# Start-up of a fused attention and mixture-of-experts kernel: transposes, context copies, one load and its statistics reordered

### Which function is being tuned?

```python
# x: (32, 128, 128)  itok: (128,)  ctx: (32, 128, 128)
def xattn(x, layer_idx, weight):
    w = weight[layer_idx]                       # one 128x128 matrix for each position s
    return jnp.einsum('bsd,sod->bso', x, w)

def ffn(x):                                     # E = 15 experts, K = 3, H = D = 128
    xt = x.reshape(n, d)
    shared = relu(xt @ sW1 + sb1) @ sW2 + sb2
    probs = softmax(xt @ router_W + router_b)
    top_p, top_i = top_k(probs, 3)
    cw = zeros((n, E)).at[arange(n)[:, None], top_i].set(top_p)
    h = relu(einsum('nd,edh->neh', xt, eW1) + eb1)
    ye = einsum('neh,ehd->ned', h, eW2) + eb2
    return shared + einsum('ned,ne->nd', ye, cw)

x = x + tanh(g_xattn[0]) * xattn(layernorm(x), itok, ctx)
x = x + tanh(g_ffn[0]) * ffn(layernorm(x))
```

### Which lines change?

In the part ahead of the loop TensorE's work on w1's low parts is split: `sum_w1(1)` now stands between the two halves of `transpose_first`, and its second product behind the second half. GpSimd copies the last four of chunk 1's sixteen context matrices; SyncE gathers the first twelve, and loads chunk 2's x ahead of them instead of behind. VectorE makes chunk 2's first statistics and means around `copy_parts_first` instead of at steps 5 and 6 of chunk 0, GpSimd's `rsqrt1(2)` moves from step 7 to 3, `norm1(2)` from 8 to 7, and its transposes from step 11 to 10.

```diff
--- before.py
+++ after.py
@@ -39,7 +39,7 @@
 
     AB_1 = dict(add=2, stats2=3, rsqrt2=4, norm2=5, transpose2=8, hi=7, lo=8, router=9, logits=9, exps=9, top3=9,
                 sums=10, gates=10, transpose3=12, copy3=12)
-    A_2 = dict(stats1=5, means1=6, rsqrt1=7, norm1=8, transpose1=11, copy1=10, cross=12, add=13, stats2=14, rsqrt2=15)
+    A_2 = dict(rsqrt1=3, norm1=7, transpose1=10, copy1=10, cross=12, add=13, stats2=14, rsqrt2=15)
     AB_2 = dict(norm2=1, transpose2=4, hi=3, lo=4, router=6, logits=6, exps=6, top3=7, sums=8, gates=9, transpose3=11,
                 copy3=10)
     A_3 = dict(stats1=0, means1=1, rsqrt1=2, norm1=3, transpose1=6, copy1=5, cross=7, add=8, stats2=9, rsqrt2=11,
@@ -67,6 +67,8 @@
 
 
     PICK_ACT = 10
+
+    PICK_POOL = 12
 
 
     CTX_PIECES = [8, 8, 8, 4, 4]
@@ -196,9 +198,9 @@
          scales_ready) = (sem(n) for n in
             ("ident_made", "neg_ident_made", "zeros_set", "fillers_set", "selector_made", "idx_step", "idx_ready", "router_padded",
              "router_split", "scales_ready"))
-        (ctx_transposed, ctx_copied_act, ctx_copied_dve, picked_act, picked_dve, w1_hi_made, w2_hi_made, w1_lo_summed, w1_lo_act,
+        (ctx_transposed, ctx_copied_act, ctx_copied_dve, picked_act, picked_dve, picked_pool, w1_hi_made, w2_hi_made, w1_lo_summed, w1_lo_act,
          w1_lo_pool, w2_lo_dve, w2_lo_pool) = (sem(n) for n in
-            ("ctx_transposed", "ctx_copied_act", "ctx_copied_dve", "picked_act", "picked_dve", "w1_hi_made", "w2_hi_made",
+            ("ctx_transposed", "ctx_copied_act", "ctx_copied_dve", "picked_act", "picked_dve", "picked_pool", "w1_hi_made", "w2_hi_made",
              "w1_lo_summed", "w1_lo_act", "w1_lo_pool", "w2_lo_dve", "w2_lo_pool"))
         (biases_transposed, biases_copied, off_summed, off_hi, off_parts, off_transposed, off_ready) = (
             sem(n) for n in ("biases_transposed", "biases_copied", "off_summed", "off_hi", "off_parts",
@@ -333,9 +335,9 @@
             sp.dma_start(w2_raw[:, 1:8, :], eW2[0:7].rearrange("e h d -> h e d")).then_inc(w2_loaded[0], 16)
             sp.dma_start(w2_raw[:, 8:NE, :], eW2[7:E].rearrange("e h d -> h e d")).then_inc(w2_loaded[1], 16)
             sp.wait_ge(idx_ready, 1)
-            gather(1)
+            load_x(sp, 2)
+            gather(1, range(0, PICK_POOL))
             write_gates(0)
-            load_x(sp, 2)
 
             sp.wait_ge(ctx_transposed, CTX_BANKS)
             spread_gates(0, range(DIRECT, len(GROUP)))
@@ -442,11 +444,27 @@
                 pool.tensor_tensor(t_lo[n][:, :], t[n], t_hi[n][:, :].bitcast(F32),
                                    ALU.subtract).then_inc(t_lo_made_pool, 1)
 
+            pool.wait_ge(idx_ready, 1)
+            at = nc.values_load_multi_w_load_instructions(
+                idx[0:1, POS + PICK_POOL:2 * POS], engines=(pool.engine,), min_val=0, max_val=NMAT - 1,
+                skip_runtime_bounds_check_because="brought into range on the chip")[1]
+
+            def pick(own):
+                pool.wait_ge(ctx_copied_act, CTX_COPIES_ACT)
+                pool.wait_ge(ctx_copied_dve, CTX_COPIES_DVE)
+                for n in own:
+                    pool.tensor_copy(ctx_of_pos[1][:, n, :],
+                                     ctxT[:, bass.ds(at[n - PICK_POOL], 1), :].rearrange("p a o -> p (a o)"))\
+                        .then_inc(picked_pool, 1)
+
             rsqrt1(0)
+            pool.wait_ge(picked_dve, TILES)
+            pick(range(PICK_POOL, PICK_POOL + 2))
             rsqrt_first(0)
             rsqrt_first(1)
 
             pool.wait_ge(first_normed, 2)
+            pick(range(PICK_POOL + 2, POS))
             lo_w1(0)
             rsqrt1(1)
             pool.wait_ge(gates_done, 1)
@@ -519,10 +537,11 @@
 
                 pe.wait_ge(xnT_copied, c + 1)
                 if c == 1:
-                    pe.wait_ge(ctx_gathered[1], 16 * POS)
+                    pe.wait_ge(ctx_gathered[1], 16 * PICK_POOL)
+                    pe.wait_ge(picked_pool, POS - PICK_POOL)
                     pe.wait_ge(direct_copied_dve, 1)
                 else:
-                    pe.wait_ge(ctx_gathered[c % 2], 16 * POS * ((c + 1) // 2))
+                    pe.wait_ge(ctx_gathered[c % 2], 16 * (POS * ((c + 1) // 2) - (POS - PICK_POOL) * (c % 2)))
                     pe.wait_ge(x1_ready, c - 1)
                 if c == 2:
                     pe.wait_ge(off_ready, 1)
@@ -712,16 +731,19 @@
 
             W1_LO_BANK = [z[3], att_bank]
 
-            def sum_lo_w1(n):
-
+
+            def sum_w1(n):
                 a, b = W1_LO_PE[n]
                 if n == 0:
                     pe.wait_ge(w1_loaded[0], 32)
-                    pe.wait_ge(neg_ident_made, 1)
                 else:
                     pe.wait_ge(first_added, 1)
                 nc.tensor.matmul(W1_LO_BANK[n][:, :], ident[:, :], w1_raw[:, a:b, :].rearrange("p e h -> p (e h)"),
                                  start=True, stop=False)
+
+            def take_w1_hi(n):
+                a, b = W1_LO_PE[n]
+                pe.wait_ge(neg_ident_made, 1)
                 pe.wait_ge(w1_hi_made, n + 1)
                 nc.tensor.matmul(W1_LO_BANK[n][:, :], neg_ident[:, :], w1_hi[:, a:b, :].rearrange("p e h -> p (e h)"),
                                  start=False, stop=True).then_inc(w1_lo_summed, 1)
@@ -738,15 +760,16 @@
                 transpose_ctx(m)
             cross_first(0)
             cross_first(1)
-            sum_lo_w1(0)
+            sum_w1(0)
+            take_w1_hi(0)
             pe.wait_ge(biases_loaded, 64)
             nc.tensor.transpose(BIAS_BANK[:, 0:NE], b1rows[:, :], ident[0:NE, 0:NE]).then_inc(biases_transposed, 1)
+            keep_awake(4, z[1])
+            transpose_first(0)
+            sum_w1(1)
+            transpose_first(1)
+            take_w1_hi(1)
             keep_awake(2, z[1])
-            sum_lo_w1(1)
-            transpose_first(0)
-            keep_awake(5, z[1])
-            transpose_first(1)
-            keep_awake(3, z[1])
             first_two()
             first(0, 2)
             first(0, 3)
@@ -1274,7 +1297,10 @@
             top_three(0)
             sum_exps(0)
             gates(0)
+            stats1(2, range(0, 2))
             copy_parts_first()
+            stats1(2, range(2, 4))
+            means1(2)
             dve.wait_ge(ctx_transposed, CTX_BANKS)
             copy_spread(0)
 
```

### What does the profiler show before the change?

How to read it: one execution, slowest core, us unless ns; L and a number is a source line. 1 busy time by engine, 2 the same in 40 slices (tenths; PEclk the granted TensorE clock), 3 DMA queues, 4 the chain that set the end, 5 groups by cost and what they waited for, 6 DMA issues and landing times.

```text
span 244.9 us, 4806 instructions
## 1 busy us (share of the span) xinstructions
PE 234.6 (96%) x1343; PEld 187.3 (76%) x1343; DVE 185.7 (76%) x528; ACT 139.8 (57%) x268; POOL 161.1 (66%) x178
## 2 busy tenths in 40 slices
PE   7879999899999999999999999999999999999993
PEld 7737688578878878788778887888878878887881
DVE  3678798987889499977897689967897698745561
ACT  1486857466846873469427762579346645554431
POOL 3223857688985947596748866696459764897740
PEclk9999999999999999999999999999999999999999
DMA  6993497439773699459715952395017801880101
GB/s 191 287 312 109 123 375 224 129 95 351 225 245 88 172 388 313 115 192 385 242 55 181 415 186 63 97 388 212 3 48 289 349 7 49 276 367 0 46 1 43
DMA packets 30684, 46.74 MB, mean 191 GB/s; under 512 B 4393, under 2 KB 23114, under 8 KB 28610
## 3 DMA queue, kind: packets, MB, share of 16 engines
q1 hardware_dynamic: 30080, 46.17, 56.1%
q10 hardware_dynamic: 578, 0.26, 0.5%
HBM read 36.73 MB, written 2.34 MB: 160 GB/s over the span
## 4 chain that ended last, share of the span: by engine, by line
PE 70%; SPq 10%; DVE 7%; issue 4%; ACT 3%; DMA 2%; POOL 2%; DVEq 0%; POOLq 0%; ACTq 0%
PE z L615 9%; PE y_bank L647 9%; PE y_bank L645 9%; PE y_bank L646 9%; PE z L617 9%; PE z L616 9%; SPq L291 8%; PE y_bank L711 2%; PE att_bank L533 2%; DMA gates_all<-gates_scratch 2%; DVE t_all L1197 2%; PE att_bank L591 1%; PE flip_bank L495 1%; PE small_bank L677 1%; PE flip_bank L553 1%
## 5 line engine op out<-in xcount | busy, mean ns | idle before, releaser
L442 POOL TENSOR_TENSOR t_lo<-t_all,t_hi 128x512 fp32r<-128x512 f32 x97 | 127.0, 1320 | 49.0 <-ACT t_hi L911 48.4
L911 ACT ACTIVATE t_hi<-t_all 128x512 fp32r<-128x512 f32 x128 | 79.0, 627 | 73.4 <-DVE t_all L1197 71.9
L1197 DVE SCALAR_TENSOR_TENSOR t_all<-z,neg_b1T,gates_all 128x512 f32<-128x512 f32 x120 | 87.6, 744 | 24.5 <-PE z L617 15.0
L615 PE MATMUL z<-x_hi,w_hi 128*128 128x512 f32 x126 | 53.0, 421 | 0.2 <-ACT t_all L901 0.2
L647 PE MATMUL y_bank<-t_lo,w_hi 128*128 128x512 f32 x128 | 50.6, 395 | 0.0
L645 PE MATMUL y_bank<-t_hi,w_hi 128*128 128x512 f32 x128 | 50.5, 395 | 0.0
L646 PE MATMUL y_bank<-t_hi,w_lo 128*128 128x512 f32 x128 | 50.5, 395 | 0.0
L617 PE MATMUL z<-x_hi,w_lo 128*128 128x512 f32 x126 | 49.8, 395 | 0.0
L616 PE MATMUL z<-x_lo,w_hi 128*128 128x512 f32 x126 | 49.6, 393 | 0.0
L1206 DVE TENSOR_TENSOR t_lo<-t_all,t_hi 128x512 fp32r<-128x512 f32 x31 | 26.7, 861 | 9.1 <-ACT t_hi L911 9.1
L645 PEld LDWEIGHTS y_bank<-t_hi,w_hi 128*128 128x128 f32 x128 | 24.1, 188 | 5.8 <-ACT gates_all L886 0.4
(11 more groups left out here) (165 smaller groups left out, 267.0 us busy)
## 6 DMA issues: line engine op xcount, KB each, us to landing
gates_all<-gates_scratch SPq DMA_DIRECT2D x16, 1024.0 KB, 7.2
ctx_of_pos<-ctxT SPq DMA_DIRECT2D x112, 64.0 KB, 2.4
gates_all<-gates_scratch SPq DMA_DIRECT2D x14, 512.0 KB, 5.0
gates_all<-gates_scratch SPq DMA_DIRECT2D x8, 768.0 KB, 8.6
x_sb<-in_x SPq DMA_DIRECT2D x30, 64.0 KB, 2.1
out_dram<-out_sb SPq DMA_DIRECT2D x28, 64.0 KB, 1.7
gates_all<-in_ctx SPq DMA_DIRECT2D x3, 512.0 KB, 6.3
gates_all<-in_ctx SPq DMA_DIRECT2D x2, 256.0 KB, 7.8
```

The source lines that it names most:

```text
L442: pool.tensor_tensor(t_lo[n][:, :], t[n], t_hi[n][:, :].bitcast(F32), ALU.subtract).then_inc(t_lo_made_pool, 1)
L615: nc.tensor.matmul(zu, w1_hi[:, u, :], x2_hi[p][:, :], start=True, stop=False)
L911: nc.scalar.activation(t_hi[n][:, :], t[n], ACT.Copy).then_inc(t_hi_made, 1)
L1197: nc.vector.scalar_tensor_tensor(t[n], z[u % Z_BANKS][:, :], neg_b1T[:, u:u + 1], gates_all[:, u - 1, :], ALU.max, ALU.mult).then_inc(t_re ...
```

### How fast was the old version?

| | |
|---|---|
| time, median of 3 runs | 246.62 us (246.26 to 248.16) |
| the profiled execution's own time, and its span | 246.72 us, span 244.9 us |
| TensorE (PE) busy | 234.6 us, 96% |
| VectorE (DVE) busy | 185.7 us, 76% |
| GpSimd (POOL) busy | 161.1 us, 66% |
| ScalarE (ACT) busy | 139.8 us, 57% |
| granted TensorE clock | full in all 40 slices |
| context gathers by SyncE | 112 of 64 KB, 2.4 us from issue to landing |

### Faster or slower?

Change in run time: +1.2%.

The changed kernel took 250.37 us (median of 4 executions, 250.05 to 250.53) against 247.39 us for the kernel before in the same comparison: ratio 1.0118, 95% interval 1.0087 to 1.0150. It is slower by 2.98 us. When it was timed again in 12 executions, beside 17 of the kernel before, the ratio was 1.0040, interval 1.0010 to 1.0069; how often TensorE's clock fell is part of why these two differ, and the rest stays open.

A forecast was written before the change was run, and what follows sets the result against it. TensorE bounds the kernel from about 53 us, so only the first 50 us count: 0.6 less 0.15 less 0.25 is 0.2 us, plus 0.3 for VectorE's lighter steps, 0.5 of 246.62; forecast 246.1 us, range 244.6 to 247.5.

The forecast's parts named there:

- Where TensorE is the bound: From about 53 us TensorE is busy throughout with unchanged work; the change can only bring forward when that steady state begins.
- The front: Ahead of the loop: second half's transposes at about 19.0 instead of 19.60 us; router, gates, chunk 1's cross product 0.6 us earlier.
- the statistics in front of it: VectorE before copying the first gate row: two of chunk 2's statistics plus means, 0.81 us in 0.72 idle, cost 0.1 to 0.2.
- the chain on GpSimd: Chunk 2's rsqrt at step 3, ahead of chunk 1's second: 2.07 us against 1.82 idle, costing 0.25 us to chunk 1's router.
- VectorE's lighter steps: Chunk 0's steps 5 and 6: some 1.25 us of VectorE's work leaves, credited with 0.3 us of gain.
- the next anchor: Chunk 1's second norm, whose statistics stand ahead of step 5, so lighter steps 5 and 6 buy little.
- The rival that was named: Gathers and GpSimd's copies late for chunk 1's cross product, slowing VectorE: first chunk 1 us later, 247.6 us; no separate chance.

### Why was the prediction wrong?

**The main cause.** The change moved chunk 2's rsqrt on GpSimd from step 7 to step 3 of chunk 0, ahead of the one that chunk 1's second norm needs. This norm, and the transposes that wait for it at step 8, came 1.00 us later (39.01 to 40.01 us), and TensorE stood 1.82 us instead of 0.55. Behind that stand its granted clock fell from 2.4 to 1.2 GHz for 6.8 us, and the way to chunk 2's cross product took 11.87 us instead of 10.19. These two, 2.7 us, are most of the 3.3 us by which the span grew. In three executions in which TensorE's clock stayed full behind the late transposes, the same way took 10.04 us: in the changed kernel timed again (a stand of 1.38 us), in the changed kernel with TensorE's former order ahead of the loop (1.84 us), and in the changed kernel with 14 useless transposes put into the stand. This last one, with the chain as late as ever, took 247.47 us, ratio 1.0000 to the kernel before. With chunk 2's chain at step 5, behind the other, the kernel took 247.93 us, ratio 1.0004. The intervals of these two ratios end at 1.0026 and 1.0030, far under the 1.0118 of the first comparison, but they overlap with that of the ratio 1.0040 of the later one. And a chain of four small operations that nobody reads, put into the kernel before at the same place, made that one take 250.19 us, ratio 1.0125 (1.0041 to 1.0208, four executions).

**Where TensorE is the bound.** The prediction said that TensorE is busy in the whole of every stretch from 53 us on, and that the change acts only on when this begins. That held in its main part: 2.7 of the 3.3 us of the longer span were there at chunk 2's cross product (49.20 against 51.88 us). It missed 0.73 us: chunk 1's gates came so late that SyncE's gathers for chunk 3 were issued until 70.11 instead of 66.64 us, and the cross product of chunk 3 waited for them at 71.53 us.

**The front.** It was to come 0.6 us earlier, and chunk 1's cross product with it. The second half's transposes came 0.28 us earlier (19.60 to 19.32 us). Part of the difference is of that execution: the norm that they need ended 0.20 us later, at 19.06 instead of 18.86 us. At the first gate row 0.26 us were left, with the statistics in front of it costing almost nothing, less than the 0.1 to 0.2 us put down for them. In another profiled execution of the changed kernel the first gate row came 0.81 us earlier, and there chunk 1's cross product waited 0.95 us for SyncE's gathers and began at 28.16 us, against 28.28 in the kernel before. So this step failed as well: twelve gathers behind the load of x are issued until 26.6 to 26.8 us, the sixteen before until 26.46 us, and a front that comes earlier only meets them.

**The step that failed: the chain on GpSimd.** The prediction found the right place, the chain ahead of chunk 1's second one, saw that it costs time, and gave it 0.25 us: an idle time of 1.82 us against a chain of 2.07 us. It was mis-sized twice. The chain took 2.94 us (32.62 to 35.56), because its power took 1.43 us and its last product 0.73 us, where the other chain before had 1.04 and 0.20 us. So chunk 1's chain began 1.01 us later (34.63 to 35.64), although the work around it ran 0.27 us ahead of before. And a stand of TensorE was priced as time alone. Its price has a second term, the clock: 1.83 us to chunk 2's cross product, 11.87 against 10.04 us at a full clock.

**The clock is a risk, not a constant.** The first comparison put the loss at 2.98 us, and all of its four executions of the changed kernel had a mean granted clock of 0.979 to 0.982 (1 is 2.4 GHz throughout). In 12 more, five had 0.995 or more. Their median was 247.36 us, against 246.91 us for the 11 such executions of the kernel before beside them. So without a fall the change costs about 0.45 us, and what it costs on the whole hangs on how often the clock falls. A mean under 0.985, which needs more than the falls in the start-up and at the kernel's end, was there in 6 of 16 executions of the changed kernel and in none of 58 of the kernel before. That the clock fell at step 8 was seen only in profiled executions; for the others it is inferred from the mean. The Trainium skill, in "TensorE: Matmul & The Clock Gate", Part 1, says that the gate passes half of the pulses after idleness, and that the hardware's observation runs free of the kernel's start. By that a stand of a given length may or may not cost the clock, and the records agree: 1.82 us with a fall, 1.84 us without.

**VectorE's lighter steps.** 0.3 us were put down for 1.25 us of VectorE's work that left steps 5 and 6. With the changed kernel's steps for chunk 2 put back and the statistics left early, the kernel took 247.48 us, ratio 0.9994 (0.9960 to 1.0027). The work was taken from where VectorE had time, since it then stands until the transposes of step 8: 2.29 us idle ahead of the low part of x in the changed kernel. The reason that the prediction itself gave, that the statistics of the next anchor stand ahead of step 5, was enough to put down nothing. The lighter steps even had a price. With chunk 2's chain out of the way, at step 5, TensorE still stood 1.32 us at step 8 instead of 0.55: other operations of VectorE now ran beside the last product of chunk 1's chain, and it took 0.97 instead of 0.20 us.

**The rival that was named**, gathers and GpSimd's copies late for chunk 1's cross product, does not make the loss of the first comparison: in the profiled execution of that comparison this cross product still began 0.26 us earlier than before (28.02 against 28.28 us), and both parts were still there in the kernel with chunk 2's chain at step 5, of ratio 1.0004. But the gathers take the gain of the front away, as said above. With the load ahead of all sixteen gathers and no copies by GpSimd, that cross product waited 1.31 us for them, and the kernel took 249.68 us.

**Open.** How long a stand must be for the clock to fall: of the kernels whose profiles show stands of 1.38 to 1.84 us, 10 of 30 executions had a mean clock under 0.985, of those with 1.32 us 1 of 20. Whether TensorE's new order makes it more likely: 6 of 16 with it, 2 of 10 with the former order, which does not tell them apart. And why all four executions of the first comparison had it, but only two of the twelve later ones.

### What carries over to other kernels?

Before a small chain is moved ahead on an engine that has idle time there, compare it with what that engine's next customer waits for, and size the chain by its slowest instance in the trace, not by its fastest. An idle stretch ahead of a chain that TensorE waits for is slack only up to its length. Where TensorE will stand longer, price the clock as a second term, fill the stand with work that costs nothing, and time enough executions to see how often the clock falls: four told of 1.2%, twelve of 0.4%. And before a gain is put down for a front that comes earlier, look at everything that its next consumer waits for, here the gathers too.

### What did the runs show of the hardware that had not been expected?

- The same stand had two outcomes in executions of nearly the same kernel: 1.82 us idle and then 6.8 us at 1.2 GHz in the changed kernel, and 1.84 us idle at a full clock throughout with TensorE's former order ahead of the loop.
- The same small operations of GpSimd differ in length by what VectorE does beside them. A product on 128x4 took 0.20 us at 36.46 us in the kernel before and 0.97 us at 37.25 us in the changed kernel with chunk 2's chain at step 5, beside two of VectorE's operations with two SBUF inputs:

```profile
37.25 0.97 POOL L425 TENSOR_TENSOR shift<-neg_mean,rstd 128x4 f32<-128x4 f32 x1
```
```profile
37.15 0.68 DVE L1229 TENSOR_TENSOR t_lo<-t_all,t_hi 128x512 fp32r<-128x512 f32 x1
37.74 0.42 DVE L1235 TENSOR_TENSOR w_lo<-w_raw,w_hi 128x256 fp32r<-128x256 f32 x1
```

  The product ends at 38.22 us, 0.06 us behind the second of them. The Trainium skill, in "GPSIMD Engine Reference", Key points, says that GpSimd shares its SBUF interfaces with VectorE and contends with VectorE's operations that have two SBUF inputs; these rows agree.
- The clock can fall in the start-up as well, in four of the nine profiled executions for 3.4 us from 15.6 to 15.9 us on. The kernel before seems to have this too, inferred from its mean clocks: 22 of its 58 executions had 0.988 to 0.990, and took about 1.3 us more than the others (248.41 against 247.09 us in the largest set). The spread of its first times, 246.3 to 248.2 us, would fit that.
